# Two of eight dense shared passes moved into the last stage, first rows normalised ahead of the bias tables, and four value products behind the exponent

### What does this kernel compute?

```python
def _L0_ffn_ref(x, ...):
    xf = x.reshape(-1, d)
    sh = jax.nn.gelu(xf @ sw1 + sb1, approximate=False) @ sw2 + sb2
    logits = xf @ gate_w.T + expert_bias
    topv, topi = jax.lax.top_k(logits, TOP_K)
    ...
    routed = jnp.einsum('te,etd->td', combine, out_e)
    return (sh + routed).reshape(b, s, d)

xn = _layernorm(x, axis=-1)
s = _L0_attn_ref(xn, W_qkv, b_qkv, W_proj, b_proj)
g = _silu(_L0_ffn_ref(xn, gate_w, expert_bias, sw1, sb1, sw2, sb2, rw1, rb1, rw2, rb2))
return x + s * g
```

### What was edited?

Batches 6 and 7 have no shared pass in the stage of batch 1, no store of shared rows and no load of them. In the last stages their up product (`shup`) comes just ahead of their `gsum`, and the down product is added by TensorE into the same bank as the two routed rows. The stage of batch 1 has five routed tiles where it had three; the stages of batches 3 and 4 have 13 where they had 14.

The shared rows and the sum `g` of a batch now have one buffer, and there are three of these where two of each stood. So `gload` of batches 3 to 5 waits for the store of three batches before, a wait that ScalarE had for the store of two batches before. The projection of batches 6 and 7 is written where that of batches 0 and 1 was, because the normalised rows of 6 and 7 are still read.

At the start, the norm of batch 0 comes ahead of the statistics of batch 1 and of the bias tables. In every stage, the last four value products of the batch before stand between the start and the end of the softmax, where two stood.

```diff
-TILES_AT = {1: 3, 2: 13, 3: 14, 4: 14, 5: 13, 6: 13}
+TILES_AT = {1: 5, 2: 13, 3: 13, 4: 13, 5: 13, 6: 13}
-SHARED_AT = {1: (2, 3, 4, 5, 6, 7)}
+SHARED_AT = {1: (2, 3, 4, 5)}
+LATE = (6, 7)
 def combines():
     for b in range(B + 1):
+        out += [("shup", b, 0), ("shup", b, 1)] if b in LATE else []
         out += [("gsum", b, 0), ("gsum", b, 1)] if b < B else []
+BEHIND = 4
 def attention(b):
...
-        if b == B or 0 < b and i < ND - 2:
+        if b == B or 0 < b and i < ND - BEHIND:
             s += pv(b - 1, i)
     if 0 < b < B:
-        s += [("sm1", b)] + pv(b - 1, ND - 2) + pv(b - 1, ND - 1) + [("sm2", b)]
+        s += [("sm1", b)] + [x for i in range(ND - BEHIND, ND) for x in pv(b - 1, i)] + [("sm2", b)]
 def plan():
-        s += [("stat", b)] if b < B else []
-        s += [("tables",)] if b == 1 else []
+        s += [("stat", b)] if b < B and b != 1 else []
         if 0 <= b - 1 < B:
             s += [("norm", b - 1), ("xnput", b - 1), ("txn", b - 1, 0), ("txn", b - 1, 1)]
+        s += [("stat", 1), ("tables",)] if b == 1 else []
...
         def comb(b):
-            n = b % GS
+            n, m = b % GS, 2 * GS + b % HS        # HS = 3
...
                 if kind == "gload":
+                    if b >= HS and b not in LATE:
+                        sp.wait_ge(o_out[b % HS], 16 * (b // HS))
                     sp.dma_start(y.rearrange("p t k c -> p (t k c)"), routed_b[b]).then_inc(g_in[b], 16)
-                    sp.dma_start(sh, flat(shared_b[b])).then_inc(g_in[b], 16)
+                    if b not in LATE:
+                        sp.dma_start(sh, flat(shared_b[b])).then_inc(g_in[b], 16)
...
                 if kind == "gsum":                # ScalarE
-                    if b >= GS and j == 0:
-                        act.wait_ge(o_out[b % GS], 16 * (b // GS))
+                    if b in LATE and j == 0:
+                        act.wait_ge(o_out[b % HS], 16 * (b // HS))
...
                 if kind == "gsum":                # TensorE
-                    pe.matmul(dst[:], ident, sh[:, j * T:(j + 1) * T], start=False, stop=True).then_inc(fullsem, 1)
+                    if b in LATE:
+                        drained(pe, ("shup", b, 0), ("shup", b, 1))
+                        pair(dst[:], lambda n, c: hs[:, c, (2 * j + n) * P:(2 * j + n + 1) * P],
+                             lambda c: wts[:, 2 * E + 1, c, :], dense_pick[:], brow[:, C:2 * C], False).then_inc(fullsem, 1)
+                    else:
+                        pe.matmul(dst[:], ident, sh[:, j * T:(j + 1) * T], start=False, stop=True).then_inc(fullsem, 1)
```

More of the change, by code:

```diff
@@ L53 @@
 E = 7
-SHARED = E
 EPS = 1e-5
@@ L65 @@
 GS = 2
+HS = 3
 BANKS = 5
@@ L303, in build @@
         xnt = sb("xnt", [P, B, CH * T])
-        w1_e, w2_e = sb("w1_e", [P, E + 1, CH, C]), sb("w2_e", [P, E + 1, CH, C])
+        wts = sb("wts", [P, 2 * E + 2, CH, C])
+        w1_e, w2_e = wts[:, 0:E + 1], wts[:, E:2 * E + 1]
         wqkv = sb("wqkv", [P, CH, WIDE])
@@ L359, in build @@
         bias_tmp = kslot[1][0:BIAS_ROWS, 0:WIDE]
-        w1_f, w2_f = flat(w1_e[:]), flat(w2_e[:])
+        wts_f = flat(wts[:])
         def comb(b):
-            n = b % GS
-            return (w1_f[:, n * 2 * TC:(n + 1) * 2 * TC].rearrange("p (t k c) -> p t k c", t=TT, k=2),
-                    w2_f[:, n * TC:(n + 1) * TC], w2_f[:, (GS + n) * TC:(GS + n + 1) * TC],
+            n, m = b % GS, 2 * GS + b % HS
+            sh = wts_f[:, m * TC:(m + 1) * TC]
+            return (wts_f[:, n * 2 * TC:(n + 1) * 2 * TC].rearrange("p (t k c) -> p t k c", t=TT, k=2), sh, sh,
                     rows_f[:, C + b * TC:C + (b + 1) * TC])
@@ L406, in build @@
         sg_done, o_made = sem("sg_done"), sem("o_made")
-        o_out = [sem(f"o_out{i}") for i in range(GS)]
+        o_out = [sem(f"o_out{i}") for i in range(HS)]
         def full(eng, stage):
@@ L432, in landed, with home @@
             return 16 * sum(len(PIECES[DIST[WHOLE + j % NSH]]) + 1 for j in range(n % size, n + 1, size))
-        def near(b, i):
-            return i < WHOLE
+        def home(b):
+            return b - LATE[0] if b in LATE else b
         block = ctx.enter_context(nc.Block())
@@ L452, in _ @@
             sp.dma_start(ebias[:], expert_bias.rearrange("(a e) -> a e", a=1).to_broadcast([P, E])).then_inc(small_in, 16)
-            for raw, dst in ((w1, w1_e), (w2, w2_e)):
-                sp.dma_start(dst[:, SHARED], raw[E].rearrange("(c p) n -> p c n", p=P)).then_inc(ws_in, 16)
+            for raw, at in ((w1, 2 * E), (w2, 2 * E + 1)):
+                sp.dma_start(wts[:, at], raw[E].rearrange("(c p) n -> p c n", p=P)).then_inc(ws_in, 16)
             def shift(dst, src, d, signal):
@@ L515, in _ @@
                     sp.wait_ge(o_made, b + 1)
-                    sp.dma_start(out_b[b], comb(b)[2].rearrange("p (t c) -> p t c", c=C)).then_inc(o_out[b % GS], 16)
-            for j in range(GS):
-                sp.wait_ge(o_out[j], 16 * B // GS)
+                    sp.dma_start(out_b[b], comb(b)[2].rearrange("p (t c) -> p t c", c=C)).then_inc(o_out[b % HS], 16)
+            for b in range(B - HS, B):
+                sp.wait_ge(o_out[b % HS], 16 * (b // HS + 1))
         @block.gpsimd
@@ L629, in _ @@
                     src, free = full(act, stage)
-                    act.activation(xnt[:, b, j * T:(j + 1) * T], src[:], ACT.Copy).then_inc(free, 1)
+                    if b in LATE:
+                        act.wait_ge(sg_done, home(b) + 1)
+                    act.activation(xnt[:, home(b), j * T:(j + 1) * T], src[:], ACT.Copy).then_inc(free, 1)
                 if kind == "tx":
@@ L642, in _ @@
                     if m < 2:
-                        act.wait_ge(sh_out[0], 16 * B)
+                        act.wait_ge(sh_out[0], 16 * (B - len(LATE)))
                     act.activation(hr_t[:, m % 2], src[:, 0:C], ACT.Copy).then_inc(free, 1)
@@ L650, in _ @@
                     elif m < 2:
-                        act.wait_ge(sh_out[1], 16 * B)
+                        act.wait_ge(sh_out[1], 16 * (B - len(LATE)))
                     act.activation(ys[:, m % YR], src[:, 0:C], ACT.Copy, scale=slot_w[:, m:m + 1]).then_inc(free, 1)
@@ L913, in _ @@
                     dve.wait_ge(xo_in[b], 16)
-                    dve.tensor_tensor(g, g, xnt[:, b, :], ALU.mult).then_inc(sg_done, 1)
+                    dve.tensor_tensor(g, g, xnt[:, home(b), :], ALU.mult).then_inc(sg_done, 1)
                     dve.wait_ge(sg_done, b + 1)
@@ L934, in tokens, with pair @@
                 return mm
-            def pair(dst, left, right, pick, bias):
+            def pair(dst, left, right, pick, bias, start=True):
                 pe.matmul(dst.rearrange("p (a n) -> p a n", a=2), pick,
-                          bias.rearrange("p (a n) -> p a n", a=1).to_broadcast([P, 2, C]), start=True, stop=False)
+                          bias.rearrange("p (a n) -> p a n", a=1).to_broadcast([P, 2, C]), start=start, stop=False)
                 for n in range(2):
@@ L1002, in _ @@
                     for c in range(CH):
-                        mm = pe.matmul(dst[:], w1_e[:, SHARED, c, i * P:(i + 1) * P], xnt[:, b, c * T:(c + 1) * T],
+                        mm = pe.matmul(dst[:], wts[:, 2 * E, c, i * P:(i + 1) * P], xnt[:, b, c * T:(c + 1) * T],
                                        start=c == 0, stop=c == CH - 1)
@@ L1010, in _ @@
                     pair(dst[:], lambda n, c: hs[:, c, (2 * j + n) * P:(2 * j + n + 1) * P],
-                         lambda c: w2_e[:, SHARED, c, :], dense_pick[:], brow[:, C:2 * C]).then_inc(fullsem, 1)
+                         lambda c: wts[:, 2 * E + 1, c, :], dense_pick[:], brow[:, C:2 * C]).then_inc(fullsem, 1)
                 if kind == "mix":
@@ L1043, in _ @@
                     dst, fullsem = take(stage)
-                    pe.wait_ge(g_in[b], 32)
+                    pe.wait_ge(g_in[b], 16 if b in LATE else 32)
                     y, sh, g, xo = comb(b)
```

### What did one profiled run look like?

One profiled execution on the slowest core, in us unless ns is written; L12 is line 12 of the kernel. 1 busy time (PEld: TensorE's weight loads), 2 busy tenths in 40 slices (PEclk: granted clock), 3 DMA queues, 4 the chain that ended last, 5 costly groups with the idle time before them and its releaser, 6 DMA issues.

```text
span 537.6 us, 7211 instructions
## 1 busy us (share of the span) xinstructions
PE 451.2 (84%) x2138; PEld 353.4 (66%) x2138; DVE 433.4 (81%) x519; ACT 228.5 (42%) x550; POOL 295.1 (55%) x219
## 2 busy tenths in 40 slices
PE   0699987898988999999999988997997808299495
PEld 0588857785566888888788866886886604154152
DVE  4999479969950999869749998798789999929951
ACT  0245556643324555556555525553553411133121
POOL 2220006560532558887888888878887941530560
PEclk9999998999999999999999998999999977779888
DMA  8856517365446539935995499569937967998952
GB/s 297 278 222 191 168 39 232 102 176 138 142 145 211 158 106 251 247 114 164 256 241 168 142 257 246 152 182 263 242 96 224 259 191 268 260 303 280 322 205 76
DMA packets 45790, 107.72 MB, mean 200 GB/s; under 512 B 7031, under 2 KB 23672, under 8 KB 44731
## 3 DMA queue, kind: packets, MB, share of 16 engines
q1 hardware_dynamic: 39035, 89.71, 57.0%
q0 software_dynamic: 6720, 17.58, 11.8%
HBM read 35.95 MB, written 21.76 MB: 107 GB/s over the span
## 4 chain that ended last, share of the span: by engine, by line
PE 49%; DVE 19%; DMA 8%; POOL 8%; issue 7%; ACT 4%; SPq 4%; POOLq 0%; DVEq 0%; ACTq 0%
PE bank_d L933 16%; PE bank_d L942 11%; PE bank_d L1003 5%; DMA w_e<-shared 4%; DVE sco L845 3%; PE q_ps L942 3%; POOL acc L564 3%; PE bank_d L931 2%; POOL routed L568 2%; POOL xs L534 2%; DVE acc L908 2%; DVE kslot L840 2%; PE bank_d L938 2%; DMA xs<-normalised,reads 2%; SPq L458 2%
## 5 line engine op out<-in xcount | busy, mean ns | idle before, releaser
L564 POOL TENSOR_TENSOR acc<-acc,vslots 128x1024 f32<-128x1024 f32 x48 | 115.9, 2414 | 88.1 <-DVE vslots L901 86.7
L933 PE MATMUL bank_d<-w_e,tile_f 128*128 x560 | 145.5, 383 | 0.1
L933 PEld LDWEIGHTS bank_d<-w_e,tile_f 128*128 128x128 f32 x560 | 97.3, 192 | 8.5 <-issue 0.3
L534 POOL DMA_INDIRECT xs<-normalised,reads x70 | 76.7, 1096 | 38.9 <-ACT tile_f L634 16.7
L568 POOL DMA_INDIRECT routed<-ys,writes x70 | 74.9, 1070 | 20.6 <-issue 18.5
L901 DVE TENSOR_TENSOR vslots<-vslots,prb_ps 128x1024 f32<-128x1024 f32 x48 | 57.7, 1210 | 20.0 <-DMA vslots<-v 20.0
L840 DVE TENSOR_TENSOR kslot<-q_ps,kslot 128x1024 f32<-128x1024 f32 x48 | 58.3, 1215 | 1.5 <-DMA kslot<-rows 1.5
L931 PE MATMUL bank_d<-brow,tile_row 128*128 128x256 f32 x140 | 53.5, 382 | 5.8 <-ACT tile_f L644 4.8
L845 DVE TENSOR_REDUCE sco<-kslot 128x64 f32<-128x1024 f32 x48 | 57.4, 1209 | 0.0
L652 ACT ACTIVATE ys<-bank_d,slot_w 128x256 f32<-128x256 f32 x70 | 33.1, 473 | 35.1 <-PE bank_d L933 35.1
L1048 PE MATMUL bank_d<-w_e,cst 128*128 128x512 f32 x32 | 19.6, 697 | 32.9 <-DMA w_e<-shared 32.9
(11 more groups left out here) (138 smaller groups left out, 923.4 us busy)
## 6 DMA issues: line engine op xcount, KB each, us to landing
kslot<-rows SPq DMA_DIRECT2D x24, 448.0 KB
vslots<-v SPq DMA_DIRECT2D x24, 448.0 KB
rows<-in_x SPq DMA_DIRECT2D x16, 512.0 KB, 9.0
w_e<-routed SPq DMA_DIRECT2D x8, 1024.0 KB, 7.7
normalised<-rows SPq DMA_DIRECT2D x8, 512.0 KB, 3.0
w_e<-shared SPq DMA_DIRECT2D x8, 512.0 KB, 8.6
out_x<-w_e SPq DMA_DIRECT2D x8, 512.0 KB, 4.7
kslot<-rows SPq DMA_DIRECT2D x8, 504.0 KB
```

The source lines that it names most:

```text
L534: pool.indirect_dma_start(xs[:, m % XR, :], None, xn_dram, bass.IndirectOffsetOnAxis(ap=reads[:, m:m + 1], axis=0), bounds_check=NT * P - ...
L564: pool.tensor_tensor(dst, dst, src, ALU.add).then_inc(pv_added, 1)
L933: mm = pe.matmul(o, left(c), right(c), start=False, stop=c == CH - 1)
```

### What were the times without the change?

| | before |
|---|---|
| median of 3 runs | 541.03 us (539.05 to 541.43) |
| profiled execution | 539.52 us, span of its records 537.6 us |
| TensorE matmuls busy | 451.2 us (84%) |
| VectorE busy | 433.4 us (81%) |
| GpSimd busy | 295.1 us (55%) |
| ScalarE busy | 228.5 us (42%) |
| DMA, mean rate | 107.72 MB, 200 GB/s |
| bias tables on VectorE | from 10.18 to 15.6 us of the span |
| first transposes of normalised rows on TensorE | from 19.92 us |
| VectorE waits for the exponent on ScalarE | 30.7 us in 4 waits, the longest 14.2 us in the stage of batch 1 |
| VectorE waits for value shifts | 20.0 us in 6 waits |
| loads of shared rows | 8 of 512 KB; of routed rows 8 of 1024 KB |

### Faster or slower?

The edit cost 4.2% of the run time.

The changed kernel takes 562.44 us (559.52 to 565.23), the kernel before beside it 540.04 us (538.44 to 541.43). The ratio is 1.0415, with a 95% interval of 1.0352 to 1.0479: slower by 22 us.

The account below looks back on a forecast made before the run. The prediction took a relay of engines as the bound, mostly TensorE from 107 to about 390 us, later with GpSimd nearly as full. From 541 us it took 14 (middle) and 2 (start), added 5 (end): 530 us, between 520 and 540.

Parts of the forecast that it names:

- The step that failed: In the stage of batch 1: four value products only fill VectorE's wait for ScalarE; its 21.6 idle us leave room.
- The 14 us in the middle: Stage of batch 1: two dense passes removed from TensorE save 16.9 us, counted as 14 for GpSimd's clumped adds.
- The 2 us at the start: Start: VectorE's first normalisation no longer stands behind 5.4 us of bias tables; counted as 2 us saved.
- The 5 us of loss at the end: Last stage: batch 7's up product, Gelu and pairs add about 7.5 us, a smaller load saves about 2.5.
- the way to the other side: Loads of batches 3 to 5 wait for stores, VectorE starves, last stages grow 20 us: 545 us; slower given 0.13.

### Why was the prediction wrong?

The prediction was 530 us, between 520 and 540, as 541 - 14 - 2 + 5. Measured were 562.44 us against 540.04 us.

**The main cause, shown by experiments: loads of shifted values were issued too late.** The plan ties each load to a product three places ahead of the one that uses it. When four products instead of two were put behind the exponent, the loads tied to the first two of them moved along, and landed in SyncE's queue behind the key shifts (the loads of shifted keys) of the next batch. VectorE's wait for shifted values went from 20.0 to 79.3 us. The products alone, put into the kernel before, made it 570.78 us. Taken back to two, the rest of the change ran in 534.88 us. And with four products kept but those two loads issued where they had been, it ran in 535.75 us, with 20.9 us of waiting.

The Trainium skill, on the page "DMA: Bandwidth & Descriptors", section "Anatomy of one DMA — SWDGE (gpsimd) path", says that DMA engines do not wait on semaphores: the wait happens on the issuing sequencer before it dispatches. The trace agrees for SyncE too, though the section is on GpSimd's path: with two products behind, a store lands at 482.01 us, and the load behind it in SyncE's queue, which waits for it, starts at 482.45 us. A queue can also hold a load up without waiting: in the middle stage of the changed kernel that was looked at, it issues the four key shifts ahead of the load one after another from 366.12 to 376.99 us. SyncE's waits at key shifts for VectorE's scores, 154.8 us in the changed kernel, were 128.5 us before it, and so are not by themselves the loss.

**The step that failed** is "the four value products behind the exponent only fill its wait for ScalarE". The products were costed as VectorE's work alone, and the diff shows that a product carries a load with it. The cost can be worked out from the trace: three products in a row take 3.48 us, and the load in the middle stage that was looked at landed 10.1 us after the issue of its last part, so a load that goes out with the first of four cannot be there for the fourth. Nor did the products fill much. The wait for the exponent went from 30.7 to 7.3 us, but mostly because VectorE now stood waiting for a load at the same place: with the products moved alone, the stage of batch 1 has 17.46 us of waiting ahead of the fourth product in place of 14.19 us ahead of the exponent's sum, which comes at 174.46 us as against 174.57. With the loads in time 14.2 us of waiting for the exponent are left, against 21.3 us with two products behind, and the time is the same to within 1 us.

**The 14 us in the middle came near**, once the products are taken out, but not for the reason given. The forecast took 16.9 us for two dense passes, and 2.9 us off because GpSimd's sums, in a clump of four, would hold up gathers. With two products behind there is no such clump, and the exponent's sum (the one VectorE instruction by which the stages are measured) of batch 1 comes 11.1 us earlier (163.48 against 174.57 us), that of batch 7 13.8 us (469.83 against 483.62 us). With the clump kept and the loads early the latter is 13.2 us, so the 2.9 us had no counterpart. Another trace, with batch 0's norm behind the bias tables again, has 7.4 us there and one with five buffers 15.1 us, so the size holds to several us only.

**The 2 us at the start were not there.** The first projection stands in the list behind the transposes of batch 1 as well. The start at 19.92 us that is given for the kernel before is that of batch 1's transposes; those of batch 0 began at 17.02 us there and at 9.23 us after the change, but those of batch 1 still only at 19.34 us. Kernels with batch 0's norm ahead of the bias tables and behind them, two products behind the exponent in both, took 534.88 and 535.08 us.

**The 5 us of loss at the end were too few, and made up of other things.** Behind batch 7's exponent sum there are 54.0 us before the change, 64.3 us after it, and 63.0 us with two products behind; with five buffers instead of three, so that loads no longer wait for stores, 60.4 us, 6.4 us over before. The forecast counted 7.5 us for the late pass of batch 7 alone, less 2.5 us for a load with fewer bytes. In the chain with five buffers the passes of batches 6 and 7 both stand on TensorE, by its rows about 3.4 us for the up product and 1.1 us more in each of two down products than before, some 11 us for both batches (2 x 5.6), while Gelu is hidden behind TensorE's products. What makes up for part of it is not a smaller load: the load that is waited for is now that of batch 5, with all its bytes, and it lands 16.8 us behind batch 7's sum where that of batch 6 landed 27.3 us behind it before. That 6.4 us come near 5 is luck. Loads that wait for stores, which the forecast named only as the way to the other side, are at most some 3 us of the 9.0 us; another trace with three buffers has 61.5 us, so their share is not shown.

**The way to the other side** had the right sign and the right victim, VectorE starved of value shifts, but the wrong place. Of the 79.3 us of starving, 71.7 us are in the stages of batches 1 to 6, and they come from the order of issue, not from stores.

Without the four products the change gains 4.0 us (534.88 against 538.89 us), where the sum had 11 us, and with five buffers as well 8 us (530.77 against 538.68 us). As it was made, the four products cost 27.6 us (562.44 - 534.88) and bury its gain.

### What carries over to other kernels?

When a step is moved in a list that several engines walk, look up what else hangs on it: a load that a product issues for a later one moves with it, and its lead is then counted in the time of the instructions now between, the issues ahead of it in its own queue among them, not in places of the list. Before filling an engine's wait with work, check that the work's inputs will be there by then; a wait that goes away in one row can come back in another, larger. A ruler that doesn't move with the names of the waits, such as the time of one instruction per stage, shows what was won. Where a buffer's reuse is guarded in the queue that issues loads instead of on the engine that writes it, everything behind it in that queue waits as well.

### What did the runs show of the hardware?

TensorE's granted clock (1.00 is full speed, 2.4 GHz; 0.50 is its other level, 1.2 GHz) was lower where it had stood idle. In the changed kernel TensorE waits 33.4 us in four waits for VectorE's products before the query projections, and the granted clock is 0.91 on average from 286 to 344 us and 0.88 from 344 to 401 us, where the kernel before has 0.98 from 267 to 342 us and 1.00 from 342 to 393 us. One such wait and what follows it:

```profile
369.05 0.80 PE L955 MATMUL q_ps<-brow,qkv_pick 128*128 128x512 f32 x1 [10.77 <-DVE kslot L857]
...
369.64 3.62 PE L959 MATMUL q_ps<-wqkv,xnt 128*128 128x256 f32 x8
```

From 369.0 to 373.4 us the granted clock is 0.50, and from 377 to 388 us, with TensorE busy throughout, it is 1.00. Eight such products took 1.89 us in the kernel before, at 1.00. Over the whole run the query projections took longer; the row of the costliest groups after the change:

```profile
L959 PE MATMUL q_ps<-wqkv,xnt 128*128 128x256 f32 x128 | 37.3, 444 | 0.0
```

Before, the same 128 matmuls took 30.6 us, 382 ns each. These 6.7 us can be no large part of the loss: with the four products kept and the two loads early, 35.0 us are left of the 37.3, and that kernel takes 535.75 us.

A load of shifted values for the last product, in parts of 384 and 128 KB, was there some 10 us after the issue of its last part: 10.1 us in the middle stage of the changed kernel, and with the loads early 9.6 us from that issue (356.62 us) to the start of the product that waits for it (366.24 us).
